# A decoder layer on one core: the scan's states laid out by time, the output stored by four copies per pair of chunks

## The chip, the cores and the metric

One Trainium2 chip, one of its cores. The metric is the device time of one execution in microseconds (us). An execution is one launch of the whole layer with its inputs and outputs in HBM.

## The reference

The input is x [32 batches, 256 times, 256 features] and a context of the same shape, float32. Cut to what matters here:

```
x = x + attention(layernorm(x))                # 16 heads, one shared key and value head
# a scan over time for each batch; q = layernorm(x), k = v = context
for t in range(256):
    r      = decay * r + k[t] * v[t]
    inp    = (q[t] * r) @ Wi.T + bi
    gate   = sigmoid(inp @ Wg.T + bg)
    state  = tanh((gate * state + (1 - gate) * inp) @ A.T + inp @ Bm.T)
    out[t] = state @ Wo.T + bo
x = x + out
# int8 product: one scale for the whole tensor, from its largest absolute value
x8 = round(layernorm(x) / x_scale)
x = x + (x8 @ w8.T) * x_scale * weight_scale + bias
```

## The kernel before, in words

The program has three large stages, and each engine's instructions are written out by hand in the order in which it executes them. Semaphores alone order the engines against each other.

**Stage 1, 0 to 924 us.** One batch after the other goes through layer norm, attention and everything in the scan that does not depend on the state: `inp`, the gate, and the drive `(1 - gate) * inp @ A.T + inp @ Bm.T`. The result of attention goes to `x2_dram` and the drive to `drive_dram`, both laid out [time, batch, feature]. The gate stays in SBUF. The change only renames two of this stage's buffers, `qf` and `qres`.

**Stage 2, the scan, 924 to 1297 us.** Only `state = tanh(drive + (gate * state) @ A.T)` remains, for 32 batches at once. Features lie on the partitions (two halves of 128, index k) and the 32 batches in the free dimension, so one state is 128 partitions x 64 elements. There are 256 steps. The body of 16 steps is `step16`, which is written for each engine. One step is:

- ACT (line 857, recorded as L737, the helper `copy`) writes the tanh of a PSUM bank into `state_of(q)`.
- DVE multiplies gate and state. Line 1072 gives `uh`, the product in float16 (64 elements). Line 1074 gives `u`, the product in float32 (two halves of 32). Line 1077 gives `ul = u - uh` (two halves of 32).
- PE (line 681) multiplies 12 times with `uh`, and 8 times with `ul`, against parts of A held as weights, and adds onto the drive in the bank.
- ACT takes the next tanh.

Beside this chain the states of four steps of one parity are made into rows: `rows_quarter` (line 650, two float32 products in each step) takes 128 columns of `state` as weights and multiplies them with Wo. DVE adds the residual `xblk` (L1045, loaded by SP at L445 from `x2_dram`), takes statistics (L1048, L1050) and normalizes (L1053, L1057). The result `x3` stays in SBUF. A chunk of rows is 128 partitions, 4 times x 32 batches. At the third step of each four (`q4 == 2`) PE also executes `turn_drive` (L660), two float32 transposes that bring the next chunk's drive into the bank. It does so before that step's rows and products.

The state buffer holds 16 steps. `state_of(q)` (line 267) gives the place of step q. The four steps of one parity share 128 columns, in the order (batch, time), so the 32 batches of one step lie 4 elements, 16 bytes, apart:

```
return state[:, q // 8, :, P * (q % 2):P * (q % 2 + 1)]\
    .rearrange("p k (b t) -> p k b t", t=4)[:, :, :, q % 8 // 2]
```

The rows of a chunk, and with them all of `x3`, thus lie on the partitions in the order (batch, time). Two neighbouring chunks hold the even and the odd times of 8 time positions.

**Stage 3, the int8 layer, 1309 to 1352 us.** It works on chunks of 8 times (two of the chunks above side by side, 512 elements on each partition), 32 in all: POOL rounds, PE turns (L706), ACT copies (L875), PE multiplies (L716), ACT and DVE rescale (L881, L1104), PE turns back (L728), and DVE adds the residual into `yout` (`add_residual`, L1110). SP stores each chunk by one copy of 256 KB (`store`, L460). `yout` has four buffers of one chunk each, made of `xin` and `xres`, and DVE waits with chunk i for the store of chunk i - 4.

Of the kernel before, what the change touches and what calls it, by code (L numbers as in the profile page):

```python
# [14 lines left out]
P = 128  # L15
B = 32
S = 256
# [3 lines left out]
KD = D // P  # L21
# [60 lines left out]
def wait(eng, sem, value):  # L82

    if isinstance(value, int) and value <= 0:
        return
    eng.wait_ge(sem, value)
# [13 lines left out]
def chunks(eng, *parts):  # L100


    def work(n, i):
        for do, lag in parts:
            if not isinstance(n, int) or 0 <= 4 * n + i - lag < S // 8:
                do(n, i - lag)

    for n in range(S // 32):
        for i in range(4):
            work(n, i)  # L110
    for i in range(max(lag for _, lag in parts)):
        work(S // 32, i)


def bass_decoder_layer(nc, x, ctx_in, wq, bq, wk, bk, wv, bv, wo, bo, Wi, bi, Wg, bg, A, Bm, Wo, bo2, decay,
                       w8, wscale, bias, row_masks, out):
    with ExitStack() as st:
        def sb(name, shape, dt=F32):
            return st.enter_context(nc.sbuf_tensor(name, shape, dt))

        def psum(name, shape, dt=F32):
            return st.enter_context(nc.psum_tensor(name, shape, dt))

        def sem(name):
            return st.enter_context(nc.semaphore(name))
# [37 lines left out]
        xin = sb("xin", [P, 2, KD, D])  # L163
        xhat = sb("xhat", [P, KD, D])
        ln1 = sb("ln1", [P, KD, 8])
        xhatT = sb("xhatT", [P, KD, S])
        qf = sb("qf", [P, KD, S])
        qres = sb("qres", [P, KD, S])
        qpart = sb("qpart", [P, 3, KD, S], BF16)
        kf = sb("kf", [P, 3, S])  # L170
        kh = sb("kh", [P, 2, S], BF16)
# [9 lines left out]
        xres = sb("xres", [P, 2, KD, D])  # L181
# [20 lines left out]
        state = xres  # L202
        gnow = attn[:, :, :].rearrange("p k (t b) -> p k t b", b=B)

        turned_y = [cin[:, 0], cin[:, 1], attn[:, :, :], attnT[:, :, :]]
        yout = [xin[:, 0], xin[:, 1], xres[:, 0], xres[:, 1]]
        quantT = [t[:, k].bitcast(BF16).rearrange("p (k b q) -> p k b q", k=KD, b=2) for t in (th, inp) for k in range(KD)]


        bank = [psum(f"bank{i}", [P, 512]) for i in range(8)]  # L210
# [21 lines left out]
        q_loaded = [sem(f"q_loaded{i}") for i in range(RING)]  # L232
        dblk_loaded = [sem(f"dblk_loaded{i}") for i in range(2)]
        xblk_loaded = [sem(f"xblk_loaded{i}") for i in range(4)]
        out_stored = [sem(f"out_stored{i}") for i in range(4)]
        max_loaded = [sem(f"max_loaded{i}") for i in range(RING)]


# [27 lines left out]

        def state_of(q):

            return state[:, q // 8, :, P * (q % 2):P * (q % 2 + 1)]\
                .rearrange("p k (b t) -> p k b t", t=4)[:, :, :, q % 8 // 2]  # L270

        def rows8(n, i):

# [85 lines left out]
        def _(sp):  # L359
# [80 lines left out]
            def load_residual(n, c):  # L440

                wait(sp, V("x3_ready"), n * 4 + (c - 3))
                eight = x2_dram[n * 16 + 8 * (c // 2):n * 16 + 8 * (c // 2) + 8, :, :]\
                    .rearrange("(t two) b d -> two b t d", two=2)
                sp.dma_start(xblk[:, c % 4], eight[c % 2]).then_inc(xblk_loaded[c % 4], 16)  # L445

            def step16(n):
                for c in range(4):
                    load_drive(n, c)
                    if 4 * n + c >= 1:  # L450
                        load_residual(n, c - 1)

            for n in range(S // 16):
                step16(n)
            load_residual(S // 16, -1)


            def store(n, i):
                sp.wait_ge(V("out_ready"), n * 4 + (i + 1))
                sp.dma_start(out[:, bass.ds(n * 32 + 8 * i, 8), :].rearrange("b (t two) d -> b t (two d)", two=2),  # L460
                             yout[i % 4].rearrange("p two d -> p (two d)")).then_inc(out_stored[i % 4], 16)

            chunks(sp, (store, 0))
            for i in range(4):
                sp.wait_ge(out_stored[i], 16 * (S // 32))

        @block.tensor
        def _(pe):
            pe.wait_ge(V("const_set"), 3)

            def turn_weights():

                pe.wait_ge(V("w_ready"), 16 * N_LOADS)
                for n, (src, dst, _) in enumerate(turned):
                    if dst is W8T:
                        pe.wait_ge(V("w8_cast"), 1)
                    wait(pe, V("setup_e"), n - 1)
                    for k in range(KD):
                        for m in range(KD):
                            ins = pe.transpose(sbank[n % 2][:, k * D + m * P:k * D + (m + 1) * P],  # L480
                                               src[:, m, k * P:(k + 1) * P], ident[:, :])
                    ins.then_inc(V("setup_t"), 1)
                pe.wait_ge(V("setup_e"), len(turned))
# [251 lines left out]
        def _(act):  # L735
# [15 lines left out]
            def turned_weights():  # L751
                act.wait_ge(V("w_ready"), 16 * N_LOADS)
                copy(turned[-1][0], w8_raw[:, :, :].bitcast(I8), "w8_cast")
                copy(bg_c[:, :], bg_c[:, :], "bg_halved", scale=0.5)
                for n, (_, dst, scale) in enumerate(turned):
                    act.wait_ge(V("setup_t"), n + 1)
                    copy(dst[:, :, :].rearrange("p k n -> p (k n)"), sbank[n % 2][:, :], "setup_e", scale=scale)
                act.wait_ge(V("bg_halved"), 1)
# [93 lines left out]
            def step16(n, last=False):  # L852
                for q in range(16):
                    i, q4 = q // 4, q % 4

                    act.wait_ge(V("step_summed"), n * 16 + (q + 1))
                    copy(state_of(q),
                         mbank[i % 2][:, 0:KD * P].rearrange("p (m t b) -> p m t b", m=KD, b=B)[:, :, q4, :],
                         "state_ready", ACT.Tanh)
                    if q4 == 1 and i < 3:  # L860
                        gates(n, i + 1)
                    if q4 == 1 and i == 3 and not last:
                        gates(n + 1, 0)
# [23 lines left out]
        def _(dve):  # L887
# [143 lines left out]
            dve.wait_ge(V("x2_stored"), 16 * B)  # L1031
            dve.wait_ge(V("pv_ready"), 4 * B)
            dve.memset(state_of(15), 0.0).then_inc(V("state_zero"), 1)
            dve.wait_ge(V("state_zero"), 1)

# [24 lines left out]
            def step16(n):  # L1060
                for q in range(16):
                    i, j = q // 4, q % 2
                    last = state_of((q - 1) % 16)

                    summed, *halves = (v if isinstance(n, int) else dve.compute_val(v)
                                       for v in (n * 16 + q, n * 32 + (2 * q + 1), n * 32 + (2 * q + 2)))

                    if isinstance(n, int) and n == 0 and q == 0:
                        dve.wait_ge(V("gates_ready"), 1)
                    g = gnow[:, :, q % 8, :]  # L1070
                    wait(dve, V("state_ready"), summed)
                    dve.tensor_tensor(uh[:, j], g, last, ALU.mult).then_inc(V("u_high"), 1)  # L1072
                    for k in range(KD):
                        dve.tensor_tensor(u[:, j, k], g[:, k], last[:, k], ALU.mult).then_inc(V("u_full"), 1)  # L1074
                    for k in range(KD):
                        dve.wait_ge(V("u_full"), halves[k])
                        dve.tensor_tensor(ul[:, j, k], u[:, j, k], uh[:, j, k], ALU.subtract).then_inc(V("u_low"), 1)  # L1077
                    lag, piece = ((3, 0), (3, 1), (4, 3), (3, 2))[q % 4]
                    if not (isinstance(n, int) and 4 * n + i < lag):
                        row_work(n, i - lag, piece)  # L1080
# [24 lines left out]
                                  ALU.mult, ALU.add).then_inc(V("ff_second"), 1)  # L1105

            def add_residual(n, i):
                dve.wait_ge(V("ff_back"), n * 4 + (i + 1))
                wait(dve, out_stored[i % 4], 16 * (n + i // 4))
                dve.tensor_tensor(yout[i % 4], bank[6 + i % 2][:, :].rearrange("p (b d) -> p b d", b=2),  # L1110
                                  x3[:, bass.ds(n * 8 + 2 * i, 2), :], ALU.add).then_inc(V("out_ready"), 1)

            chunks(dve, (add_residual, 4), (rescale_second, 2))


# [33 lines left out]
```

## Time and profile before

| what | value |
|---|---|
| median of 3 runs | 1354.29 us (1353.31 to 1354.75) |
| the profiled execution's own time | 1354.15 us |
| its span in the profile | 1352.3 us |
| PE busy | 1222.0 us (90%) |
| DVE busy | 1008.3 us (75%) |
| ACT busy | 630.7 us (47%) |
| POOL busy | 341.8 us (25%) |
| granted TensorE clock, mean | 0.909 of 2.4 GHz |

The span is the time from the first to the last instruction of the profiled execution; the execution's own time is 1.85 us more, and 0.14 us under the median of the runs. PE is busy in nearly all of the span, but the share is an average over stages with different limits, and the ends of matmuls are modelled. So the page's chain of waits and the windows of each stage are read beside it.

### The profile page before, as it was taken

The page shows a single profiled execution, that of the slowest core. Times are in us where ns is not written, and L with a number is a line of the kernel's source. Part 1 is how long each engine was busy: PE and PEld are TensorE (multiplying, and loading weights), DVE is VectorE, ACT ScalarE, POOL GpSimd, SP SyncE. Part 2 cuts the span into 40 slices and gives each one's busy share as a digit, 9 for nine tenths or more (in the row PEclk, how much of TensorE's full clock was granted, in tenths as well). Part 3 has the DMA queues.
Part 4 walks back from the last instruction along what each step waited for, and adds up shares of the span by engine and source line. Part 5 has one row for each costly group of instructions (what it writes and reads, how often), then busy time and mean ns, then how long its engine had stood idle before and what let it go on. Part 6 is the DMA issues. An engine that isn't in the chain of part 4 may idle for free.

```text
span 1352.3 us, 32897 instructions
## 1 busy us (share of the span) xinstructions
PE 1222.0 (90%) x12281; PEld 904.0 (67%) x12281; DVE 1008.3 (75%) x3371; ACT 630.7 (47%) x1481; POOL 341.8 (25%) x491
## 2 busy tenths in 40 slices
PE   2768999999999999999999999986888888888878
PEld 2435676766777666677666766665777777777778
DVE  2757787788778778878877877544777777777778
ACT  1235555655655665565565555642222222222236
POOL 1112232323224233322422322220111111111151
PEclk7779999999999999999999999997787776887879
DMA  7453465354445446445444543111111111111115
GB/s 126 68 93 68 88 98 114 76 106 96 98 96 95 108 87 98 105 84 101 92 107 88 97 106 67 50 39 59 45 49 49 49 49 47 47 48 46 45 51 204
DMA packets 152388, 109.55 MB, mean 81 GB/s; under 512 B 15014, under 2 KB 148134, under 8 KB 152230
## 3 DMA queue, kind: packets, MB, share of 16 engines
q1 hardware_dynamic: 150240, 107.33, 36.8%
q8 instruction: 99, 1.62, 0.5%
q14 instruction: 59, 0.48, 0.2%
q10 hardware_dynamic: 1990, 0.12, 0.1%
HBM read 69.39 MB, written 37.75 MB: 79 GB/s over the span
## 4 chain that ended last, share of the span: by engine, by line
PE 80%; DVE 8%; ACT 5%; DMA 3%; issue 3%; SPq 0%; POOL 0%; ACTq 0%; DVEq 0%; POOLq 0%
PE bank L681 14%; PE bank L497 13%; PE bank L510 9%; PE bank L531 9%; PE bank L629 8%; PE bank L543 8%; PE bank L489 5%; ACT xres L737 5%; DVE uh L1072 4%; PE bank L596 4%; PE bank L518 2%; PE bank L573 2%; PE bank L660 2%; PE bank L650 1%; DMA pool<-q_parts 1%
## 5 line engine op out<-in xcount | busy, mean ns | idle before, releaser
L955 DVE TENSOR_REDUCE mx<-bank 128x2 f32<-128x512 f32 x512 | 345.6, 681 | 185.9 <-PE bank L543 182.0
L737 ACT ACTIVATE pool<-bank 128x512 f32<-128x512 f32 x512 | 306.2, 600 | 311.3 <-PE bank L531 306.4
L543 PE MATMUL bank<-ka,pool 96*128 96x256 bf16 x1024 | 200.0, 277 | 36.7 <-DMA pool<-q_parts 25.9
L737 ACT ACTIVATE xres<-bank 128x64 f32<-128x64 f32 x256 | 73.1, 286 | 284.7 <-PE bank L681 284.7
L531 PE MATMUL bank<-pool,kb 97*128 97x512 bf16 x512 | 196.6, 386 | 0.3 <-ACT pool L737 0.3
L543 PEld LDWEIGHTS bank<-ka,pool 96*128 96x128 bf16 x1024 | 99.1, 99 | 127.9 <-DMA pool<-q_parts 27.4
L681 PE MATMUL bank<-uh,Apart 128*128 128x32 f16 x3072 | 124.8, 184 | 54.8 <-DVE uh L1072 50.0
L681 PEld LDWEIGHTS bank<-uh,Apart 128*128 128x128 bf16 x3072 | 100.2, 101 | 104.1 <-DVE uh L1072 102.0
L650 PE MATMUL bank<-WoT,xres 128*128 128x128 f32 x512 | 147.0, 382 | 0.0
L510 PE MATMUL bank<-pool,vst 128*32 128x256 f32 x2048 | 138.3, 387 | 5.3 <-DVE attn L901 2.6
L1072 DVE TENSOR_TENSOR uh<-attn,xres 128x64 f16<-128x64 f32 x256 | 69.7, 272 | 80.9 <-ACT xres L737 76.5
L312 POOL TENSOR_TENSOR qres<-qf,qpart 128x512 f32<-128x512 f32 x32 | 37.2, 1162 | 280.5 <-ACT qpart L737 280.5
L650 PEld LDWEIGHTS bank<-WoT,xres 128*128 128x128 f32 x512 | 103.3, 253 | 0.0
L681 PE MATMUL bank<-ul,Apart 128*128 128x32 f16 x2048 | 101.3, 185 | 0.0
L337 POOL TENSOR_SCALAR ln<-ln 128x1 f32<-128x1 f32 x64 | 17.3, 270 | 328.3 <-DVE ln L1050 328.3
L510 PEld LDWEIGHTS bank<-pool,vst 128*32 128x32 f32 x2048 | 56.4, 109 | 55.7 <-issue 18.6
L1074 DVE TENSOR_TENSOR u<-attn,xres 128x32 f32<-128x32 f32 x512 | 85.6, 209 | 0.0
L320 POOL TENSOR_SCALAR ln<-ln 128x2 f32<-128x2 f32 x64 | 14.1, 221 | 279.0 <-DVE ln L914 279.0
L531 PEld LDWEIGHTS bank<-pool,kb 97*128 97x128 bf16 x512 | 49.9, 98 | 50.9 <-issue 37.3
L1077 DVE TENSOR_TENSOR ul<-u,uh 128x32 f16<-128x32 f32 x512 | 79.4, 189 | 0.0
L681 PEld LDWEIGHTS bank<-ul,Apart 128*128 128x128 bf16 x2048 | 76.0, 101 | 0.0
L327 POOL TENSOR_TENSOR xres<-xres,bo_row 128x256 f32<-128x256 f32 x64 | 70.6, 1123 | 10.2 <-DVE xn L920 9.2
(128 smaller groups left out, 2232.3 us busy)
## 6 DMA issues: line engine op xcount, KB each, us to landing
pool<-q_parts SPq DMA_DIRECT2D x192, 128.0 KB, 4.9
q_parts<-qpart SPq DMA_DIRECT2D x32, 384.0 KB, 2.7
xin<-in_x_dram SPq DMA_DIRECT2D x32, 256.0 KB, 3.0
xres<-in_x_dram SPq DMA_DIRECT2D x32, 256.0 KB, 3.1
cin<-in_ctx_dram SPq DMA_DIRECT2D x32, 256.0 KB, 3.7
x_rows<-xres SPq DMA_DIRECT2D x32, 256.0 KB, 2.1
drive_rows<-drive SPq DMA_DIRECT2D x32, 256.0 KB, 2.2
cin<-drive_rows SPq DMA_DIRECT2D x64, 128.0 KB, 2.0
```

What stands on the lines that cost most here:

```text
L497: ins = pe.matmul(dst[:, m * S:(m + 1) * S], w[:, k, m * P:(m + 1) * P], act[:, k, :], start=(k == 0), stop=(k == KD - 1))
L510: ins = pe.matmul(pvbank[32 * j:32 * (j + 1), :], vst[:, r, kt, :], prob[:, k4 % 2, kt, j, :], start=(kt == 0), stop=(kt == KD - 1), skip_ ...
L531: pe.matmul(sbank[step % 2][:, :], kb[0:MROW + 1, r, kt * P:(kt + 1) * P], qx[0:MROW + 1, r, h:h + 2, :], start=True, stop=True).then_inc( ...
L543: ins = pe.matmul(mbank[step % 2][:, e * S:(e + 1) * S], qx[0:MROW, r, h + e, m * P:(m + 1) * P], ka[0:MROW, r, :], start=True, stop=True)
L629: ins = pe.matmul(dbank[1][:, m * D:(m + 1) * D], act[:, k, m * P:(m + 1) * P], w[:, k, :], start=(act is inp and m == 0 and k == 0), stop ...
L650: ins = pe.matmul(sbank[c % 2][:, half * P:(half + 1) * P], state[:, c % 4 // 2, k, c % 2 * P:(c % 2 + 1) * P], WoT[:, k, half * P:(half + ...
L681: ins = pe.matmul(acc[:, m], Apart[:, w, k, m * P:(m + 1) * P], rhs[:, q % 2, k, :], start=False, stop=(rhs is ul and k == KD - 1 and w == ...
L737: act.activation(dst, src, func, **kw).then_inc(V(signal), 1)
L955: dve.tensor_reduce(mx[:, s.ring(MAXES, 2), H * m + h:H * m + h + 2], mbank[step % 2][:, :].rearrange("p (e q) -> p e q", e=2), AX_X, ALU. ...
L1072: dve.tensor_tensor(uh[:, j], g, last, ALU.mult).then_inc(V("u_high"), 1)
L1074: dve.tensor_tensor(u[:, j, k], g[:, k], last[:, k], ALU.mult).then_inc(V("u_full"), 1)
L1077: dve.tensor_tensor(ul[:, j, k], u[:, j, k], uh[:, j, k], ALU.subtract).then_inc(V("u_low"), 1)
```

## The change

`state_of(q)` now gives 32 neighbouring columns: the state buffer and all rows that come from it are in the order (time, batch). Three things follow from that. The residual load reads `x2_dram` in the order (time, batch) as well. In the output tensor, whose order is [batch, time, feature], a chunk is no longer one simple pattern with batches outermost. So it is stored by four copies, one for each 32 partitions, which hold one time position of each parity. One copy takes two chunks, r = 0 and 1. `yout` becomes three buffers of two chunks each, and the third of them is `qboth`, the buffers `qf` and `qres` of stage 1 put side by side.

```
-        qf = sb("qf", [P, KD, S])
-        qres = sb("qres", [P, KD, S])
+        qboth = sb("qboth", [P, 2, KD, S])
+        qf, qres = qboth[:, 0], qboth[:, 1]
...
-        yout = [xin[:, 0], xin[:, 1], xres[:, 0], xres[:, 1]]
+        yout = [xin, xres, qboth]
...
-        out_stored = [sem(f"out_stored{i}") for i in range(4)]
+        out_stored = [sem(f"out_stored{i}") for i in range(3)]
...
         def state_of(q):
 
-            return state[:, q // 8, :, P * (q % 2):P * (q % 2 + 1)]\
-                .rearrange("p k (b t) -> p k b t", t=4)[:, :, :, q % 8 // 2]
+            at = B * (4 * (q % 2) + q % 8 // 2)
+            return state[:, q // 8, :, at:at + B]
...
-                    .rearrange("(t two) b d -> two b t d", two=2)
+                    .rearrange("(t two) b d -> two t b d", two=2)
...
             def store(n, i):
+                if i % 2 == 0:
+                    return
+                pair = 2 * n + i // 2
                 sp.wait_ge(V("out_ready"), n * 4 + (i + 1))
-                sp.dma_start(out[:, bass.ds(n * 32 + 8 * i, 8), :].rearrange("b (t two) d -> b t (two d)", two=2),
-                             yout[i % 4].rearrange("p two d -> p (two d)")).then_inc(out_stored[i % 4], 16)
+                times = out[:, 16 * pair:16 * (pair + 1), :].rearrange("b (r t two) d -> t b r (two d)", r=2, t=4)
+                for t in range(4):
+                    sp.dma_start(times[t], yout[pair % 3][B * t:B * (t + 1)].rearrange("p r two d -> p r (two d)"))\
+                      .then_inc(out_stored[pair % 3], 16)
 
             chunks(sp, (store, 0))
-            for i in range(4):
-                sp.wait_ge(out_stored[i], 16 * (S // 32))
+            for i in range(3):
+                sp.wait_ge(out_stored[i], 64 * len(range(i, S // 16, 3)))
...
             def add_residual(n, i):
+                pair = 2 * n + i // 2
                 dve.wait_ge(V("ff_back"), n * 4 + (i + 1))
-                wait(dve, out_stored[i % 4], 16 * (n + i // 4))
-                dve.tensor_tensor(yout[i % 4], bank[6 + i % 2][:, :].rearrange("p (b d) -> p b d", b=2),
+                if i % 2 == 0:
+                    wait(dve, out_stored[pair % 3], 64 * (pair // 3))
+                dve.tensor_tensor(yout[pair % 3][:, i % 2], bank[6 + i % 2][:, :].rearrange("p (b d) -> p b d", b=2),
                                   x3[:, bass.ds(n * 8 + 2 * i, 2), :], ALU.add).then_inc(V("out_ready"), 1)
```

PE, ACT and POOL execute the same instructions in the same order. What moves is the stores and the waits for them. SP's queue at the border of stages 2 and 3, before (x_rows and drive_rows are `x2_dram` and `drive_dram`; the first rows are the last loads of the scan):

```order
L437 DMA cin<-drive_rows 128x256 [waits drive_turned]
L445 DMA xin<-x_rows 128x1x256 [waits x3_ready] x2
L460 DMA out_dram<-xin 32x4x512 [waits out_ready] x2
L460 DMA out_dram<-xres 32x4x512 [waits out_ready] x2
L460 DMA out_dram<-xin 32x4x512 [waits out_ready] x2
```

and with the change, where the store's line is 465:

```order
L437 DMA cin<-drive_rows 128x256 [waits drive_turned]
L445 DMA xin<-x_rows 128x1x256 [waits x3_ready] x2
L465 DMA out_dram<-xin 32x2x512 [waits out_ready]
L465 DMA out_dram<-xin 32x2x512 x3
L465 DMA out_dram<-xres 32x2x512 [waits out_ready]
L465 DMA out_dram<-xres 32x2x512 x3
L465 DMA out_dram<-qboth 32x2x512 [waits out_ready]
L465 DMA out_dram<-qboth 32x2x512 x3
```

A store of 32 x 4 pieces of 512 elements after each chunk has become four stores of 32 x 2 such pieces after every second chunk, the first of which alone waits. That makes 64 stores in place of 32.

DVE near the end of stage 3, before:

```order
L1110 TENSOR_TENSOR xin<-bank,pool 128x512 [waits out_stored0,ff_back]
L1104 TENSOR_SCALAR attn<-bank,scol,bias_c 128x256 [waits ff_back,ff_summed]
L1110 TENSOR_TENSOR xin<-bank,pool 128x512 [waits out_stored1,ff_back]
L1104 TENSOR_SCALAR attnT<-bank,scol,bias_c 128x256 [waits ff_back,ff_summed]
L1110 TENSOR_TENSOR xres<-bank,pool 128x512 [waits out_stored2,ff_back]
```

and the same place with the change (line 1110 is now 1117, line 1104 is 1109):

```order
L1117 TENSOR_TENSOR xres<-bank,pool 128x512 [waits out_stored1,ff_back]
L1109 TENSOR_SCALAR attn<-bank,scol,bias_c 128x256 [waits ff_back,ff_summed]
L1117 TENSOR_TENSOR xres<-bank,pool 128x512 [waits ff_back]
L1109 TENSOR_SCALAR attnT<-bank,scol,bias_c 128x256 [waits ff_back,ff_summed]
L1117 TENSOR_TENSOR qboth<-bank,pool 128x512 [waits out_stored2,ff_back]
```

The order is the same; the wait for a store is now at every second residual add, and is for the store three pairs earlier.

## Rows read from the trace of the kernel before

**Rows 1.** Windows by stage: busy us of each engine, PEclk, DMA share, GB/s.
```profile
924.00:1297.00 373.00, 316.21 (x5756) 267.00 (x5757) 285.23 (x1589) 88.36 (x319) 54.16 (x124) 0.75 0.16 47
1309.00:1352.30 43.30, 39.34 (x358) 37.32 (x355) 35.48 (x62) 30.99 (x59) 15.69 (x24) 1.00 0.52 195
```

**Rows 2.** Waits, 945 to 1297 us: us in total, times, longest.
```profile
DVE uh L1072 <- ACT xres L737: 66.0, 184, 0.7
PE bank L681 <- DVE uh L1072: 45.9, 140, 0.4
```

**Rows 3.** The chain through two steps, from 1055 us: start, us, what.
```profile
1055.32 0.51 PE bank L660 x2
1055.82 0.43 PE bank L650 x2
1056.25 0.55 PE bank L681 x20
1056.82 0.30 ACT xres L737
1057.14 0.28 DVE uh L1072
1057.47 0.78 PE bank L681 x20
```

**Rows 4.** Windows of the scan around these two places; PEclk third from the end.
```profile
1049.00:1058.00 9.00, 8.72 (x151) 7.45 (x148) 7.12 (x41) 2.20 (x8) 1.78 (x4) 0.50 0.21 60
1059.00:1064.00 5.00, 4.08 (x90) 3.51 (x90) 4.10 (x23) 1.12 (x5) 0.86 (x2) 1.00 0.21 56
```

**Rows 5.** Timeline of PE at either clock: start us, us, engine, line, op.
```profile
1056.41 0.37 PE L681 MATMUL bank<-ul,Apart 128*128 128x32 f16 x8
1057.82 0.41 PE L681 MATMUL bank<-ul,Apart 128*128 128x32 f16 x8
1061.77 0.47 PE L681 MATMUL bank<-uh,Apart 128*128 128x32 f16 x12 [0.20 <-DVE uh L1072]
```

**Rows 6.** Timeline of ACT: the first and last of 248 tanh, 938 to 1297.
```profile
938.77 0.28 ACT L737 ACTIVATE xres<-bank 128x64 f32<-128x64 f32 x1 [1.17 <-PE bank L681]
...
1294.63 0.29 ACT L737 ACTIVATE xres<-bank 128x64 f32<-128x64 f32 x1 [1.16 <-PE bank L681]
```

**Rows 7.** Groups by shape, scan: count, busy us, mean ns, idle before.
```profile
L737 ACT ACTIVATE xres<-bank 128x64 f32<-128x64 f32 x256 | 73.1, 286 | 284.7 <-PE bank L681 284.7
L1072 DVE TENSOR_TENSOR uh<-attn,xres 128x64 f16<-128x64 f32 x256 | 69.7, 272 | 80.9 <-ACT xres L737 76.5
L1074 DVE TENSOR_TENSOR u<-attn,xres 128x32 f32<-128x32 f32 x512 | 85.6, 209 | 0.0
L1077 DVE TENSOR_TENSOR ul<-u,uh 128x32 f16<-128x32 f32 x512 | 79.4, 189 | 0.0
```

**Rows 8.** Groups by shape, contiguous neighbours of these.
```profile
L737 ACT ACTIVATE pvs<-bank 128x256 f32<-128x256 f32 x128 | 48.7, 380 | 1.0 <-PE bank L510 1.0
L737 ACT ACTIVATE vst<-bank 128x32 f32<-128x32 f32 x32 | 6.2, 194 | 3.6 <-PE bank L602 3.6
L901 DVE TENSOR_TENSOR attn<-bank,rsum 128x64 f32<-128x64 f32 x256 | 45.2, 218 | 2.4
L1013 DVE TENSOR_SCALAR gate<-th 128x512 f32<-128x512 f32 x32 | 22.5, 703 | 0.0
```

**Rows 9.** Line 460 on SP: ns min/median/max, and us to landing.
```profile
L460 SPq DMA_DIRECT2D out_dram<-xres x16: 538/539/539, 1312.5 to 1349.5; - x16
DMA to landing us min/median/max: 2.3/2.4/3.5
```

**Rows 10.** The same for line 414, which stores to q_parts.
```profile
L414 SPq DMA_DIRECT2D q_parts<-qpart x32: 372/372/402, 18.5 to 818.4; - x32
```

**Rows 11.** Timeline of DVE: the last residual add, 1348.79.
```profile
1348.79 0.69 DVE L1110 TENSOR_TENSOR xres<-bank,pool 128x512 f32<-128x512 f32 x1 [0.17 <-PE bank L728]
```

**Rows 12.** Window of one us with only the copies of line 419.
```profile
511.00:512.00 1.00, 1.00 (x11) 0.85 (x9) 1.00 (x3) 1.00 (x3) 0.78 (x2) 1.00 1.30 114
```

## The prediction

> **What bounds the kernel now.** I read the stages first. The scan, 924 to 1297 us, takes 373 us, with PE busy in 316 us of them and the granted clock at 0.75 of full speed. The int8 stage, 1309 to 1352.3 us, has PE busy in 39 of 43 us at full clock [rows 1]. PE looks like the bound of both. The waits of the scan tell otherwise: DVE waits 66 us for ACT's tanh and PE waits 46 us for DVE's `uh` [rows 2]. So a loop PE, ACT, DVE, PE sets the pace there. The chain of waits then shows the length of its parts in two neighbouring steps [rows 3]. In the second, from ACT's start at 1056.82 us: tanh 0.30, `uh` 0.28, PE's 20 products 0.78, and some 0.09 us of gaps. That makes 1.45 us, and nothing else of PE is in it. In the first, the step with `turn_drive`, the chain never leaves PE: the transposes take 0.51, the rows 0.43 and the products 0.55 us, and the state arrives in time. These two steps were executed at the lower clock level, 1.2 GHz, as the window around them shows (0.50). Some five us later at 2.4 GHz (1.00) [rows 4], PE stands idle for 0.20 us before `uh` in the same kind of step [rows 5], so there ACT and DVE set the pace in a `turn_drive` step too.
>
> The tanh starts of the scan, the first and last of 248 in [rows 6], are 1.44 us apart on average: (1294.63 - 938.77) / 247. Of the 247 distances, 47 are 1.46 us or longer. I take these as the PE-bound `turn_drive` steps, 48 of all 64, and the other 208 of the 256 steps as bound by ACT and DVE.
>
> **The change part by part.**
>
> *ACT's write of the state.* The tanh writes 64 elements 16 bytes apart, and takes 286 ns [rows 7]. ACT's contiguous copies out of PSUM take 194 ns for 32 elements and 380 ns for 256 [rows 8], which is 0.83 ns an element, so 64 would take 194 + 32 x 0.83 = 221 ns. The tanh is 65 ns over that line. With the change it writes 32 neighbouring elements at a time. Whether the spacing costs these 65 ns isn't shown: tanh and copy differ as well. Bounds: 0 to 65 ns. Against a gain speaks DVE's L1013, which writes elements 128 bytes apart at 703 ns for 512 [rows 8], 1.4 ns each, not dear at all. For it speaks that DVE's reads of just this buffer show the same excess (next part). I take 65.
>
> *DVE's read of the state.* `uh` reads the same 64 spaced elements, 272 ns. A contiguous result of 64 elements (L901) takes 218 ns [rows 8], so 54 ns are over. `u`, 32 elements, is at 209 ns where `ul`, also 32 but with contiguous inputs, is at 189 ns [rows 7]: 20 ns over. 54 for 64 elements and 20 for 32 are both near 0.7 ns an element, which is why I believe it is the spacing. Bounds: 0 to 54 ns for `uh`; I take 54.
>
> *How much of it is on the path.* Both stand in the loop of the 208 steps: 208 x (0.065 + 0.054) = 24.8 us. In the 48 PE-bound steps an earlier state only waits longer, gain 0 as long as the clock is low in them. If all were at the high clock, 48 x 0.119 = 5.7 us more. Second, `ul` comes two `u` and one `uh` earlier, by 0.054 + 2 x 0.020 = 0.094 us. PE's 8 products with `ul` take 0.41 us where PE came to them right away, and 0.37 us where it was late and `ul` had long been there [rows 5]. I read the 0.04 us as a wait for the second `ul`, and give it to half of the 192 steps without `turn_drive`, as many as the clock of 0.75 puts at the lower level: 96 x 0.04 = 3.8 us; bounds 0 and 192 x 0.04 = 7.7 us. What else is on PE covers this: without `turn_drive` its rows and products need 0.43 + 0.55 = 0.98 us at the lower clock, under the new step of 1.32 us. On DVE, the piece of row work after `ul` stays beside PE's products.
>
> *The residual load.* Its source is now read time by time. A copy of twice its size lands in 2.4 us (median) [rows 9]; four buffers let SP issue the load three chunks, 12 steps or over 15 us, before DVE needs it. Even five times slower it stays hidden: cost 0. If it took over 15 us, the adds of L1045 would come late, and PE's rows behind them. SP issues the drive loads behind these, but its instruction does not wait for the landing.
>
> *The stores.* Work in stage 3 is the same, in the same order, and the pace stays if SP and the copies keep up. The stores out of `xres` started from 1312.5 us (chunk 2) to 1349.5 us (chunk 31) [rows 9]: 37.0 / 29 = 1.28 us a chunk, 2.55 us a pair. SP's queue: 4 issues a pair in place of 2. The issue of the old store takes 0.539 us [rows 9], that of line 414, whose pattern has the same shape on both sides as the new ones, 0.372 us [rows 10]. I take 0.45: 4 x 0.45 = 1.8 us, less than 2.55 us; it would bind from 0.64 us on. The new wait on DVE, at each even chunk, is for the store of the pair three back. That pair was ready five chunks earlier, 5 x 1.28 - 0.69 = 5.7 us, and its four stores have landed 3 x 0.45 + 2.4 = 3.8 us after that. Behind the waiting add stand `rescale_second` and with it PE's `turn_back`. These are covered by 1.9 us. No cost inside the stage. The end: the last add ends at 1348.79 + 0.69 = 1349.48 us [rows 11]. So far one store followed it; now four do, the last issued 3 x 0.45 = 1.35 us later. Cost 1.4 us; bounds 3 x 0.372 = 1.1 us, and 3.0 us if the copies drain at half the pace besides.
>
> *Ports.* A copy now reads 32 partitions at a time. The stage moves 195 GB/s at a DMA share of 0.52 [rows 1], so the engines could carry about 375. Copies with 16 partitions on one side moved 114 GB/s, in pieces of 512 bytes, [rows 12]. Whatever lies between is possible for 32. The stage needs 524 KB in 2.55 us, 206 GB/s.
>
> The Trainium skill speaks against the change here ("SBUF — State Buffer", section "Door 1: The DMA port swizzle"): partitions 0 to 31 reach 8 of 16 ports, and it gives 189 GB/s for them at 1 MiB. By that rule a pair would take 2.77 us, an estimate from the page's figure, and the stage about 16 x 0.22 = 3.5 us longer. No row here shows a copy of 32 partitions.
>
> *Sum.* 24.8 + 3.8 - 1.4 = 27.2 us less. From the profiled execution's own 1354.15 us (span 1352.3 and 1.85 around it; 0.14 under the median of the runs) to 1327.0 us.
>
> **The rivals.**
>
> *Only DVE's reads get shorter.* The 65 ns are the tanh's own. L1013's cheap spaced writes speak for it. Then 208 x 0.054 + 3.8 - 1.4 = 13.6 us less: 1340.5 us. Chance 0.13.
>
> *The spacing costs nothing*, and the change does not do what the new layout suggests: the excesses belong to the operations themselves, and only the longer end is left. 1354.15 + 1.4 = 1355.6 us. Two engines with excesses at one buffer speak against it. Chance 0.05.
>
> *The slower side: the copies become the bound of the int8 stage.* If 32 partitions moved no more than the 114 GB/s of the 16-partition copies, a pair would take 4.6 us in place of 2.55, DVE would wait in each even add for the store three pairs back, and PE's `turn_back` behind it. 16 x 2.05 = 32.8 us more, and 3.4 us at the end, against 28.6 saved: 1354.15 + 36.2 - 28.6 = 1361.8 us. It turns the sign from a pair of about 4.1 us, 128 GB/s. That the pieces are 2 KB here and were 512 bytes there speaks against it. Chance 0.05.
>
> *Copies at half pace.* Two engines to a port would halve the 375 GB/s to 188: a pair takes 2.79 us, 16 x 0.24 = 3.8 us more, and the end 1.6 us more than forecast, 1332.4 us. This is what the page's rule would do here, as a mechanism. Chance 0.10.
>
> *The clock follows.* With the same work of PE in steps that are 8% shorter, the higher level is granted in most of the scan, and the 48 PE-bound steps gain as well: 1327.0 - 5.7 = 1321.3 us. The clock is 1.00 where PE is nearly always busy [rows 1], which speaks for it. Chance 0.10.
>
> **How the numbers follow.** The forecast, 1327.0 us, has a chance of 0.57. A run of this kernel can be told from no change from about 0.2% on, 2.7 us. Faster by more are the forecast, the reads alone, half pace and clock: 0.57 + 0.13 + 0.10 + 0.10 = 0.90. Within it is the spacing that costs nothing, 0.05. Slower is the bound by copies, 0.05. The range is 1319 to 1341.5 us. It takes in the clock case with the upper bound of the `ul` term partly, half pace, and the reads alone, and leaves out the last two cases and the fringes of the others.
>
> **What would show it.** In the changed profile: the tanh group at 220 ns (286 before), `uh` at 218 (272), `u` at 190 (209), `ul` unchanged; tanh starts 1.32 us apart or less in 208 steps and still 1.47 in the `turn_drive` steps at the lower clock; the scan at 345 us in place of 373. The int8 stage keeps its chunk pace, its last add is followed by four stores, and the landing of the last is some 1.4 us later than before. SP's issues take under 0.64 us. A tanh still at 286 ns makes the first step wrong. DVE waits on DMA in the residual adds would show the copies as the bound. Idle time of PE before `uh` that stays although ACT and DVE are shorter would mean that the loop had another part that I don't see.

## The result and the profile after

The changed kernel takes 1313.76 us (median of 4 runs, 1312.58 to 1316.6), where the kernel before took 1354.52 us in 4 runs. The ratio is 0.9703, with a 95% interval of 0.9685 to 0.9721: 40.8 us faster. That is the side that was forecast, but lies below the range of 1319.0 to 1341.5 us. The profiled execution has 1312.58 us with a span of 1310.8 us. All times compared here come from executions in the same, fast state; one execution of a later variant, `after_no_ul_wait`, took 1887.85 us at a mean granted clock of 0.554, where the other three had 0.933 to 0.945, and is not counted.

The groups by shape of the changed kernel, to be held against [rows 7]:

```profile
L742 ACT ACTIVATE xres<-bank 128x64 f32<-128x64 f32 x256 | 57.1, 223 | 255.8 <-PE bank L686 255.8
L1077 DVE TENSOR_TENSOR uh<-attn,xres 128x64 f16<-128x64 f32 x256 | 57.7, 225 | 64.3 <-ACT xres L742 64.1
L1079 DVE TENSOR_TENSOR u<-attn,xres 128x32 f32<-128x32 f32 x512 | 73.3, 184 | 0.0
L1082 DVE TENSOR_TENSOR ul<-u,uh 128x32 f16<-128x32 f32 x512 | 75.2, 188 | 0.0
```

The tanh fell from 286 to 223 ns, `uh` from 272 to 225 and `u` from 209 to 184; `ul` did not change. The chain of waits of the changed kernel, in two neighbouring steps without `turn_drive` and then in one with it (start us, us, what), answers to [rows 3]:

```profile
1051.44 0.71 PE bank L686 x20
1052.18 0.23 ACT xres L742
1052.43 0.24 DVE uh L1077
1052.72 0.71 PE bank L686 x20
...
1054.71 0.51 PE bank L665 x2
1055.21 0.43 PE bank L655 x2
1055.64 0.53 PE bank L686 x20
```

A plain step now has 0.71 us of products, 0.23 of tanh, 0.24 of `uh` and gaps of some 0.09 us: 1.27 us. The products are shorter too, 0.71 us where they were 0.76 to 0.78 us. The step with `turn_drive` shown here has the lengths that it had at the low clock level in [rows 3], and still never leaves PE. The window of the scan (us; busy us of PE, PEld, DVE, ACT, POOL; granted clock, DMA share, GB/s), first of the kernel before, then after:

```profile
927.00:1250.00 323.00, 274.90 (x5034) 231.68 (x5030) 247.80 (x1385) 77.69 (x281) 46.60 (x106) 0.75 0.16 48
```

```profile
927.00:1250.00 323.00, 271.87 (x5659) 224.11 (x5658) 256.14 (x1565) 75.29 (x315) 49.90 (x121) 0.94 0.18 53
```

The granted clock rose from 0.75 to 0.94. The first and last of the 256 tanh in the timeline of ACT, and the first of the kernel before:

```profile
925.38 0.22 ACT L742 ACTIVATE xres<-bank 128x64 f32<-128x64 f32 x1 [5.20 <-PE bank L686]
...
1252.05 0.22 ACT L742 ACTIVATE xres<-bank 128x64 f32<-128x64 f32 x1 [1.07 <-PE bank L686]
```

```profile
927.18 0.28 ACT L737 ACTIVATE xres<-bank 128x64 f32<-128x64 f32 x1 [5.29 <-PE bank L681]
```

The last tanh before started at 1294.63 us [rows 6]. From the first tanh to the last it was 367.45 us, or 1.441 us a step, and is 326.67 us, or 1.281 us a step: 40.8 us less. Counted over the timeline, 10 steps of the changed kernel are 1.46 us or longer, where 47 were. Of these 47, 43 are steps with `turn_drive`; the other 4 are plain steps of some 1.45 us, which the rounding of the starts lifts over the line. The scan alone thus accounts for the whole change. The other pieces are small. The first tanh came 1.8 us earlier, a difference that lies in stage 1, which the change leaves as it was. The stretch from the last tanh to the end of the last residual add is 54.85 us before and 54.75 us after. The end behind that add grew, as the last add in the timeline of DVE and the last stores in that of SP's queue show (1310.8 is the span):

```profile
1306.11 0.69 DVE L1117 TENSOR_TENSOR xin<-bank,pool 128x512 f32<-128x512 f32 x1 [0.17 <-PE bank L733]
```

```profile
1302.56 1.74 SPq L465 DMA_DIRECT2D out_dram<-xres  x4
1304.92 1.74 SPq L465 DMA_DIRECT2D out_dram<-qboth  x4
1306.83 1.76 SPq L465 DMA_DIRECT2D out_dram<-xin  x4
```

From 1306.80 us to the end it is 4.0 us, where it was 1352.3 - 1349.48 = 2.8 us: a cost of 1.2 us. The issue of a store and its landing, answering to [rows 9]:

```profile
L465 SPq DMA_DIRECT2D out_dram<-xres x20: 315/430/618, 1271.1 to 1303.9; - x20
DMA to landing us min/median/max: 1.9/2.2/3.5
```

Inside the int8 stage the pace did not change, although the DMA engines work longer on the same bytes. Two windows of 30 us, before and after:

```profile
1312.00:1342.00 30.00, 30.00 (x277) 28.96 (x276) 26.15 (x47) 24.16 (x46) 12.69 (x19) 1.00 0.54 203
```

```profile
1270.00:1300.00 30.00, 30.00 (x277) 28.97 (x276) 26.15 (x47) 24.06 (x47) 12.03 (x18) 1.00 0.80 205
```

PE is busy throughout both. The rate is 203 and 205 GB/s, but the DMA share is 0.54 before and 0.80 after.

### The profile page after: what moved, and what is told of

The parts are those of the page before. It is cut to its first block, busy times and chain, and to the rows that moved or that the text cites. A ratio compares the mean times of both kernels' runs of the same rounds, so it can differ in the third digit from the quotient of the medians.

```text
span 1310.8 us, 32913 instructions
## 1 busy us (share of the span) xinstructions
PE 1183.5 (90%) x12281; PEld 866.4 (66%) x12281; DVE 983.8 (75%) x3371; ACT 617.2 (47%) x1481; POOL 338.8 (26%) x491
## 4 chain that ended last, share of the span: by engine, by line
PE 78%; DVE 11%; ACT 4%; issue 3%; DMA 3%; SPq 0%; POOL 0%; ACTq 0%; DVEq 0%; POOLq 0%
PE bank L502 13%; PE bank L686 11%; PE bank L515 10%; PE bank L536 9%; PE bank L634 8%; PE bank L548 8%; PE bank L494 5%; PE bank L601 4%; DVE uh L1077 4%; ACT xres L742 3%; PE bank L523 2%; PE bank L578 2%; DVE ln L1053 2%; DMA pool<-q_parts 2%; DVE mx L960 1%
## 5 line engine op out<-in xcount | busy, mean ns | idle before, releaser
L742 ACT ACTIVATE xres<-bank 128x64 f32<-128x64 f32 x256 | 57.1, 223 | 255.8 <-PE bank L686 255.8
L686 PE MATMUL bank<-uh,Apart 128*128 128x32 f16 x3072 | 120.4, 179 | 52.0 <-DVE uh L1077 47.3
L686 PEld LDWEIGHTS bank<-uh,Apart 128*128 128x128 bf16 x3072 | 95.6, 97 | 100.3 <-DVE uh L1077 99.8
L655 PE MATMUL bank<-WoT,xres 128*128 128x128 f32 x512 | 121.3, 324 | 0.0
L312 POOL TENSOR_TENSOR qboth<-qboth,qpart 128x512 f32<-128x512 f32 x32 | 37.1, 1159 | 278.4 <-ACT qpart L742 278.4
L1077 DVE TENSOR_TENSOR uh<-attn,xres 128x64 f16<-128x64 f32 x256 | 57.7, 225 | 64.3 <-ACT xres L742 64.1
L686 PE MATMUL bank<-ul,Apart 128*128 128x32 f16 x2048 | 94.5, 179 | 0.0
L515 PEld LDWEIGHTS bank<-pool,vst 128*32 128x32 f32 x2048 | 56.4, 109 | 55.7 <-issue 23.3
L655 PEld LDWEIGHTS bank<-WoT,xres 128*128 128x128 f32 x512 | 82.6, 205 | 0.0
L1079 DVE TENSOR_TENSOR u<-attn,xres 128x32 f32<-128x32 f32 x512 | 73.3, 184 | 0.0
L686 PEld LDWEIGHTS bank<-ul,Apart 128*128 128x128 bf16 x2048 | 69.2, 97 | 0.0
```

What stands on the lines that cost most here:

```text
L515: ins = pe.matmul(pvbank[32 * j:32 * (j + 1), :], vst[:, r, kt, :], prob[:, k4 % 2, kt, j, :], start=(kt == 0), stop=(kt == KD - 1), skip_ ...
L655: ins = pe.matmul(sbank[c % 2][:, half * P:(half + 1) * P], state[:, c % 4 // 2, k, c % 2 * P:(c % 2 + 1) * P], WoT[:, k, half * P:(half + ...
L686: ins = pe.matmul(acc[:, m], Apart[:, w, k, m * P:(m + 1) * P], rhs[:, q % 2, k, :], start=False, stop=(rhs is ul and k == KD - 1 and w == ...
L742: act.activation(dst, src, func, **kw).then_inc(V(signal), 1)
```

## The experiments

Each edit is made to the kernel before unless the text says that it is made to the changed one. `near_of(q)` is the changed kernel's `state_of(q)`, 32 neighbouring columns, and `state_of(q)` is the old one, 16 bytes apart. Line numbers in their profiles are shifted by the added lines.

### Reads alone, the write alone

```
-                    last = state_of((q - 1) % 16)
+                    last = near_of((q - 1) % 16)
```

> The kernel before, but DVE reads uh's and u's second input from 32 neighbouring columns, while ACT still writes the state 16 bytes apart. The products are then not those of the recurrence (other columns of the same buffer are read); the number and size of all operations is unchanged. Theory A (spacing costs time, and PE waits for the second ul): uh 272 to 225 ns, u 209 to 184 ns, tanh stays at 286 ns, PE's 20 products 0.76 to 0.71 us, so 0.10 us less in 208 steps, about 1334 us. Rival B (PE never waits for ul, its products got shorter for another reason): only uh counts, 208 x 0.047 = 10 us less, about 1345 us. Rival C (the durations belong to the operations): 1354.5 us.

```
-                    copy(state_of(q),
+                    copy(near_of(q),
```

> The kernel before, but ACT writes the state to 32 neighbouring columns, while DVE still reads 16 bytes apart. The values read are then not those of the recurrence. Theory A: tanh 286 to 223 ns, uh and u unchanged, 208 x 0.063 = 13 us less, about 1341 us; if the clock also rises with the shorter steps, up to 5 us less again. Rival C (tanh's own duration): tanh stays at 286 ns, 1354.5 us.

Reads alone took 1331.5 us against 1354.17 us, ratio 0.9831 (0.9816 to 0.9846), 22.7 us less. The write alone took 1340.35 us, ratio 0.9896 (0.9881 to 0.9911), 13.8 us less. The groups by shape, first of the reads alone, then of the write alone:

```profile
L742 ACT ACTIVATE xres<-bank 128x64 f32<-128x64 f32 x256 | 72.7, 284 | 262.8 <-PE bank L686 262.8
L1077 DVE TENSOR_TENSOR uh<-attn,xres 128x64 f16<-128x64 f32 x256 | 57.7, 225 | 82.0 <-ACT xres L742 78.1
L1079 DVE TENSOR_TENSOR u<-attn,xres 128x32 f32<-128x32 f32 x512 | 73.5, 185 | 0.0
```

```profile
L742 ACT ACTIVATE xres<-bank 128x64 f32<-128x64 f32 x256 | 57.1, 223 | 283.0 <-PE bank L686 283.0
L1077 DVE TENSOR_TENSOR uh<-attn,xres 128x64 f16<-128x64 f32 x256 | 69.8, 273 | 66.6 <-ACT xres L742 66.1
L1079 DVE TENSOR_TENSOR u<-attn,xres 128x32 f32<-128x32 f32 x512 | 86.0, 209 | 0.0
```

Each duration moves exactly where the access became contiguous, and nowhere else: the spacing costs DVE's reads 0.7 to 0.8 ns an element and ACT's write 1 ns an element, 63 of the 65 ns that stood over the line. Theory A holds in both and rival C falls; for the reads rival B falls too, since 10 us would have been all that `uh` gives. The two gains make 36.5 us. The change has 4.3 us more. Counted over the timelines, 26 steps are still 1.46 us or longer with the reads alone and 34 with the write alone, all of them with `turn_drive`, and 10 with both: a step that PE bounds at the low clock level gains nothing from either edit. The parts on the clock below bear on that.

### Which read: uh or u

Only `u`, or only `uh`, is read from neighbouring columns.

```
-                        dve.tensor_tensor(u[:, j, k], g[:, k], last[:, k], ALU.mult).then_inc(V("u_full"), 1)
+                        dve.tensor_tensor(u[:, j, k], g[:, k], near[:, k], ALU.mult).then_inc(V("u_full"), 1)
```

> The kernel before, but only u (the float32 products behind ul) is read from neighbouring columns; uh is read 16 bytes apart as before, and the tanh is written so. ul is then not the remainder of uh. Theory A (PE waits for the second ul): u 209 to 184 ns, ul is ready 0.05 us earlier, PE's 20 products 0.76 to about 0.72 us, 208 x 0.04 = 8 us less, about 1346 us. Rival B (no wait for ul): u is off the loop, 1354.5 us and products at 0.76 us.

```
-                    dve.tensor_tensor(uh[:, j], g, last, ALU.mult).then_inc(V("u_high"), 1)
+                    dve.tensor_tensor(uh[:, j], g, near, ALU.mult).then_inc(V("u_high"), 1)
```

> The kernel before, but only uh is read from neighbouring columns; u, and the tanh's write, stay 16 bytes apart. ul is then not the remainder of uh. Together with u_near it splits reads_near (22.7 us less). Theory A: uh's own 0.047 us in each step is on the loop and the second ul, 0.047 us earlier after the tanh, stays as late behind PE's earlier start as before, so PE's 20 products stay near 0.76 us: 255 x 0.047 = 12 us less, about 1342 us. Rival (uh also takes the wait for ul away): products at 0.71 us, 22 us less, about 1332 us.

`u` alone: 1343.22 us, ratio 0.9915 (0.9898 to 0.9931), 11.0 us less. `uh` alone, against 1353.14 us: 1342.73 us, ratio 0.9925 (0.9908 to 0.9941), 10.4 us less. A piece of the chain of each, first `u`, then `uh` alone:

```profile
1060.68 0.28 DVE uh L1077
1061.01 0.71 PE bank L686 x20
```

```profile
1060.33 0.23 DVE uh L1077
1060.61 0.76 PE bank L686 x20
```

This separates two things that the change does at once. With `u` alone `uh` keeps its 0.28 us and the products shrink to 0.71; with `uh` alone it shrinks to 0.23 and the products stay at 0.76. `uh` is in the loop by its own duration. `u` is in it because PE's last 8 products wait for the second `ul`. A faster `uh` brings `ul` earlier, but PE as well, so the wait stays.

### No wait for ul

```
-                    for rhs, ws in ((uh, 3), (ul, 2)):
+                    for part, rhs, ws in ((0, uh, 3), (1, uh, 2)):
                         for k in range(KD):
-                            if rhs is ul:
-                                pe.wait_ge(V("u_low"), n * 32 + (2 * q + k + 1))
```

> The kernel before, but PE's last 8 products of a step take uh in place of ul and don't wait for ul; DVE still computes u and ul, and nothing reads ul. The float16 remainder is thus left out of the sum. Theory A: the products take 0.71 us, 208 x 0.05 = 10 us less, about 1344 us. Rival B: 1354.5 us.

1336.6 us, ratio 0.9869 (0.9854 to 0.9884), 17.6 us less, more than the theory asked. Its chain, first where the granted clock is 0.98, then where it is 0.50, with the window of the latter:

```profile
1061.20 0.28 DVE uh L1070
1061.53 0.68 PE bank L679 x20
...
1080.68 0.72 PE bank L679 x20
```

```profile
1080.50:1081.50 1.00, 0.93 (x23) 0.82 (x23) 0.94 (x6) 0.07 (x1) 0.00 (x0) 0.50 0.08 19
```

The kernel before at the high level (for the low level see the 0.78 us at 1057.47 in [rows 3]):

```profile
1060.34 0.76 PE bank L681 x20
```

Without the wait the products take 0.68 us at the high level and 0.72 us at the low one. So in the kernel before PE waited for `ul` some 0.08 us in a step at the high level, where its products run faster and so come to `ul` sooner, and some 0.06 us at the low one. The contiguous reads of `u` take 0.05 us of the 0.08 away. It also says that some 0.03 us are left in the changed kernel. The same edit there:

> The changed kernel, but PE's last 8 products of a step take uh in place of ul and don't wait for ul; nothing reads ul, the remainder is left out of the sum. Theory A (0.03 us of the wait for ul is left after the change, as the products take 0.71 us here and took 0.68 us without the wait): 255 x 0.03 = 7.7 us less, about 1306 us. Rival B (the change took all of the wait away): 1313.8 us.

1312.41 us against 1353.14 us, ratio 0.970 (0.9684 to 0.9716), where the change without this edit had 0.9703: no gain that can be told. Counted over the timeline, 159 steps are 1.24 us long, 0.03 us under the change's 1.27, so the wait is gone as theory A said. But 22 steps with `turn_drive` are 1.46 us or longer, where the change has 10, and the granted clock fell:

```profile
927.00:1250.00 323.00, 275.94 (x5706) 229.52 (x5705) 256.10 (x1571) 75.89 (x317) 48.80 (x121) 0.87 0.18 54
```

At 0.87 in place of 0.94 more of the `turn_drive` steps are PE-bound, and 49 others are 1.28 to 1.30 us long. Tanh to tanh it is 1.2707 us on average against 1.2811, 2.6 us in the whole scan and not the 7.7 us that the plain steps promise. Theory A's size fails for this kernel: the clock took back two thirds. Why it fell here, with shorter steps, is open: in the kernel before, the same edit raised it from 0.75 to 0.83.

### What the clock is worth

```
                         rows_quarter(n, i - 2, q4)
+                    if q4 != 2:
+                        for _ in range(3):
+                            pe.matmul(bank[5][:, 0:P], identb[:, :], identb[:, :], start=True, stop=True)
```

> The kernel before, with three extra bf16 products of 128 columns into an unused bank in each step without turn_drive, ahead of the wait for uh; nothing reads them. It tests whether the clock follows PE's activity, and what the clock alone is worth. Theory A (with less idle time on PE the high level is granted): granted clock of the scan from 0.75 to over 0.9, the 1.47 us steps vanish, the tanh starts 1.425 us apart in place of 1.441, 255 x 0.016 = 4 us less, about 1350 us. Rival D (the clock has nothing to do with it, or the filler stands in the way of uh): clock at 0.75, 1354 us or more.

1350.33 us against 1353.75 us, ratio 0.9975 (0.9966 to 0.9984), 3.4 us less, with more work on PE. The window of its scan:

```profile
927.00:1250.00 323.00, 277.25 (x5560) 235.43 (x5560) 247.65 (x1386) 78.20 (x281) 45.71 (x106) 0.97 0.17 50
```

The granted clock is 0.97, where it is 0.75 without the filler, and the steps are 1.430 us apart on average in place of 1.441; 3 of them are 1.46 or 1.47 us long, where 45 were (2 more, near 1.57 us, stand in both). Theory A holds: with more work on PE in the gaps of the loop the granted clock was higher, and that alone is worth 3 us in the kernel before.

### The stores

The changed state layout with the old store, one copy for each chunk and four buffers:

```
-                sp.dma_start(out[:, ...].rearrange("b (t two) d -> b t (two d)", two=2),
+                sp.dma_start(out[:, ...].rearrange("b (t two) d -> t b (two d)", two=2),
```

> The changed state layout, but the output is stored as in the kernel before: one copy of 128 partitions for each chunk, four buffers, now with the four times as the outer dimension of the output's pattern. Theory E (the outer dimension sets how many DMA engines share a copy: 4 here, at some 23 GB/s each, 375/16): a chunk takes 262144/(4 x 23.4) = 2.8 us, the int8 stage 32 x 1.5 = 48 us longer than with the four copies, about 1361 us. Rival F (the pattern's order doesn't matter): one issue and 256 KB at the end as before, 1.2 us less than the change, about 1312.5 us.

1357.09 us against 1353.75 us, ratio 1.003 (1.0019 to 1.0040): slower than the kernel before, as theory E said, though not by all of its 1361 us, and 43.3 us slower than the change. Its int8 stage in a window, and its longest waits there (us in total, times, longest):

```profile
1280.00:1340.00 60.00, 34.31 (x269) 28.08 (x269) 26.61 (x47) 23.23 (x45) 4.11 (x7) 0.98 0.27 103
```

```profile
DVE xres L1110 <- DMA out_dram<-xres: 21.0, 14, 2.1
DVE xin L1110 <- DMA out_dram<-xin: 20.3, 14, 1.9
```

The DMA share stands at 0.27, about 4 of 16 engines, and the rate at 103 GB/s. DVE waits for the stores in 28 of 32 residual adds, and all other engines behind it. The Trainium skill states the rule ("DMA: Bandwidth & Descriptors", section "Why a DMA increments its semaphore by 16 and not by 1"): the slowest dimension of both access patterns sets how many engines, up to 16, share a copy. With 4 times outermost that is 4, and this run agrees, 103 GB/s against 203. With one copy the time layout of the state would have gained nothing; with four, each with 32 batches outermost, it does.

### Small repairs of what the change leaves

The two transposes of `turn_drive` in two steps, and then also the last pair's third and fourth copy issued by ACT:

```
-                    if q4 == 2 and not (last and i == 3):
-                        turn_drive(n, i + 1)
+                    if q4 in (2, 3) and not (last and i == 3):
+                        turn_drive(n, i + 1, q4 - 2)
...
-                for t in range(4):
+                for t in range(2 if pair == S // 16 - 1 else 4):
...
+            act.wait_ge(V("out_ready"), S // 8)
+            for t in (2, 3):
+                act.dma_start(times[t], ...).then_inc(out_stored[pair % 3], 16)
```

> The changed kernel, with the two transposes of turn_drive in two neighbouring steps in place of one. Theory A (ten steps with turn_drive at the low clock were PE-bound at 1.47 us): none is left, 10 x 0.20 = 2 us less, about 1311.8 us. Rival: these steps were long for another reason, or the clock falls more often: 1313.8 us.

> turn_split, and the last pair's third and fourth copy are issued by ACT, which has finished, beside SP's first and second. Theory: the last copy is issued 2 x 0.43 us earlier, the end after the last residual add 4.0 us to 3.1 us, so 0.9 us less than turn_split, about 1311 us. Rival (the end is the transfer, not the issue): no less than turn_split.

With the split: 1312.77 us, ratio to the kernel before 0.9695 (0.9681 to 0.9708). With both: 1311.7 us, ratio 0.9690 (0.9677 to 0.9703). The intervals of both overlap that of the change, so neither gain is settled by the times. By the timeline, the split leaves 2 steps of 1.46 us or more where there were 10, and the steps are 1.278 us apart in place of 1.281: less than 1 us, since more of the plain steps are now 1.30 us. The two queues did not shorten the end:

```profile
1303.58 0.69 DVE L1126 TENSOR_TENSOR xin<-bank,pool 128x512 f32<-128x512 f32 x1 [0.17 <-PE bank L735]
1304.30 0.86 ACTq L897 DMA_DIRECT2D out_dram<-xin  x2
1304.51 1.26 SPq L465 DMA_DIRECT2D out_dram<-xin  x2
```

ACT's copies are issued at 1304.30 us and SP's at 1304.51, behind the previous pair's. From the end of the last add, 1304.27, to the end of the span, 1308.4, it is still 4.1 us. The theory failed, and the rival, that the end is the transfer, fits the window of these 3 us (the DMA share and GB/s come last):

```profile
1304.50:1307.50 3.00, 0.00 (x0) 0.00 (x0) 0.00 (x0) 0.00 (x0) 0.00 (x0) 0.84 1.00 281
```

All 16 DMA engines are busy throughout with this pair and the one before it, so an earlier issue brings no earlier end.

## Why the prediction was wrong

**The place was right.** The loop PE, ACT, DVE in the scan set the pace, and all 40.8 us came from it.

**The write of the state.** Forecast 65 ns, measured 63, and the spacing is shown as its cause by the write alone. The row held against it, L1013 at 703 ns for 512 elements written 128 bytes apart [rows 8], was misread as not dear. The same trace has a contiguous `tensor_scalar` of this size, between two buffers in SBUF, at 427 ns:

```profile
L1021 DVE TENSOR_SCALAR inp<-AT 128x512 f32<-128x512 f32 x1 | 0.4, 427 | 1.5 <-PE bank L629 1.5
```

So L1013 speaks for a cost of spacing too, if anything. How much of the 276 ns between them is the spacing no run shows.

**The read by DVE.** Forecast 54 ns for `uh` and 20 for `u`; measured 47 and 25.

**The step that failed: the wait for `ul`.** I gave it 0.04 us in 96 steps, 3.8 us, and bounded it by 7.7 us. The runs show 0.05 us in every plain step, and `u` alone gained 11.0 us. The 0.04 us came from rows at the low clock level, and at that level it is not far off: the whole wait there is some 0.06 us. The error was to take the steps at the high level as free of the wait, without a row for them. There PE comes to `ul` sooner and waits longer, some 0.08 us. The upper bound, 7.7 us, used the low level's 0.04 us for all steps and left out the `turn_drive` steps that are not PE-bound.

**The second step that failed: the PE-bound steps.** I took 48 steps with `turn_drive` as PE-bound at the low level, before and after, with no gain, and held the clock that would free them as a rival with a chance of 0.10. The timeline has 43 such steps before and 10 after. The 33 that were freed went from 1.47 to 1.27 us, 0.20 us each and 6.6 us together. The rival had given them 0.119 us each, as if they had been no longer than the others.

The sum then comes out. In the other 212 steps tanh and `uh` gave 0.110 us each, 23.3 us (24.8 forecast), and the wait for `ul` 0.05 us each, 10.6 us (3.8 forecast). With the 6.6 us of the freed steps (nothing forecast) that is 40.5 us, against 40.8 measured in the scan. The two misses are about equal, 6.8 and 6.6 us. Either alone would have left the time just inside the range, at some 1320 us; both together put it below. Why the clock rose is only in part shown. It rose with the filler, which added work to PE, and in all five variants of the kernel before with shorter steps (0.80 to 0.84). But it fell when the changed kernel's steps were shortened further, so shorter steps alone are not a reason.

**The stores.** No cost in the stage: holds. The issue took 0.43 us against 0.45 forecast, the end cost 1.2 us against 1.4. Neither slower case came. By the windows above, a DMA engine moved 203 / (0.54 x 16) = 23.5 GB/s before and 205 / (0.80 x 16) = 16 GB/s with the change, so it is busy 1.5 times as long for a byte. With one copy of 128 partitions it was again 103 / (0.27 x 16) = 24 GB/s. This fits the rule that the prediction took from the Trainium skill ("SBUF — State Buffer", section "Door 1: The DMA port swizzle"), that partitions 0 to 31 reach 8 of 16 ports; that the ports are the cause is not shown by a run of its own. What the prediction worked out from it, a limit of 188 or 189 GB/s and a stage 4 us longer, did not come: 205 GB/s went through over 30 us, and 281 GB/s over 3 us at the end of the variant with both repairs, where several copies are under way at once.

**The residual load.** It cost nothing, as forecast. That it now keeps few DMA engines busy is shown with the last point of this document.

## What to carry to other kernels

In a loop of small instructions between engines, look at the stride of every operand: 64 float32 elements 16 bytes apart cost 47 to 63 ns more in each instruction here, a fifth to more than a quarter of a contiguous one. Follow not only the instruction that releases the next engine but all that this engine waits for in the middle of its work; a short product behind a second wait belongs to the loop as well, and a bound for it needs a row of its own at each clock level. When a layout is turned around for the engines, see which dimension becomes the outermost of the copies: splitting one copy into four cost 1.2 us, and leaving it whole 43 us.

## What the runs showed of the hardware

- Spaced float32 accesses are not equally dear. The tanh's write at 16 bytes costs 1 ns an element more and DVE's reads 0.7 to 0.8 ns. The Trainium skill ("SBUF — State Buffer", section "Door 1: The DMA port swizzle") says that accesses want at least two hits in each line of 16 bytes; four-byte elements 16 bytes apart have one, and the trace agrees. DVE's write of L1013, 128 bytes apart, takes 1.4 ns an element in total [rows 8], against 0.8 ns in the contiguous L1021, 427 ns for 512.
- Work added to PE made the kernel faster: clock 0.75 to 0.97 and 3.4 us less with three idle products in most steps. But the clock fell from 0.94 to 0.87 when the wait for `ul` was taken out of the changed kernel, and rose from 0.75 to 0.83 when it was taken out of the kernel before. No run here explains that.
- The drive loads, which the change doesn't touch, land in 2.9 us (median) in the changed kernel and in 2.0 us in the one before; it is hidden, as a load is issued two chunks, 8 steps or 10 us, before PE turns it. The row of the line in the changed kernel:

```profile
L437 SPq DMA_DIRECT2D cin<-drive_rows x64: 314/323/433, 922.0 to 1234.3; - x64
DMA to landing us min/median/max: 1.9/2.9/3.7
```

What stands ahead of them in the queue has changed: the residual load now has 4 times outermost in its source, as the store of the run with one copy has. Two windows in which a residual load moves, first before, then with the change:

```profile
1107.20:1107.75 0.55, 0.55 (x5) 0.55 (x4) 0.36 (x3) 0.46 (x2) 0.07 (x1) 0.50 0.71 218
```

```profile
1106.00:1106.75 0.75, 0.66 (x12) 0.47 (x11) 0.67 (x6) 0.53 (x2) 0.24 (x2) 1.00 0.29 27
```

The DMA share falls from 0.71 to 0.29, 4 to 5 of 16 engines. That this is what delays the drive loads is likely, but no run has the one without the other.
